# All eight tiles of the way back from the experts are summed by TensorE with diagonal weights

**Profiler page.** One profiled execution on the slowest core, in us unless ns is written; L12 is line 12 of the kernel. 1 busy time (PEld: TensorE's weight loads), 2 busy tenths in 40 slices (PEclk: granted clock), 3 DMA queues, 4 the chain that ended last, 5 costly groups with the idle time before them and its releaser, 6 DMA issues.

```text
span 634.0 us, 11095 instructions
## 1 busy us (share of the span) xinstructions
PE 553.6 (87%) x3413; PEld 477.1 (75%) x3413; DVE 360.4 (57%) x986; ACT 233.4 (37%) x601; POOL 269.5 (43%) x257
## 2 busy tenths in 40 slices
PE   8899885199989999669898778899999999999994
PEld 4666575088878988446543477799999999999994
DVE  4636786536664445627989576755444444444445
ACT  4645443145545665135020124233323232323234
POOL 3474124778987977502777610004041331404000
PEclk9979997589989999879898697899999999999998
DMA  8999891355766676300000420000120202000001
GB/s 254 376 387 385 287 310 59 116 174 174 226 209 190 192 249 186 100 0 2 0 0 1 149 75 1 2 1 21 56 76 1 75 0 74 0 0 0 0 0 67
DMA packets 58605, 70.93 MB, mean 112 GB/s; under 512 B 5681, under 2 KB 53570, under 8 KB 58562
## 3 DMA queue, kind: packets, MB, share of 16 engines
q10 hardware_dynamic: 35968, 35.26, 16.7%
q1 hardware_dynamic: 19234, 26.18, 13.1%
q0 software_dynamic: 3360, 8.93, 4.5%
HBM read 36.02 MB, written 34.34 MB: 111 GB/s over the span
## 4 chain that ended last, share of the span: by engine, by line
PE 61%; DVE 11%; POOL 8%; issue 5%; DMA 4%; ACT 3%; ACTq 0%; POOLq 0%; DVEq 0%
PE PS L1769 44%; POOL FA L731 4%; PE PS L2063 3%; DMA FA<-xg 3%; POOL xg L661 3%; DVE FA L1723 2%; DVE PS L1705 2%; PE PS L2192 2%; PE PS L1844 1%; PE PS L1866 1%; PE PS L2088 1%; PE PS L2204 1%; PE PS L2112 1%; PE PS L1993 1%; PE PS L2006 1%
## 5 line engine op out<-in xcount | busy, mean ns | idle before, releaser
L1769 PE MATMUL PS<-EW,XH 128*128 128x384 f32 (+3 forms) x764 | 215.1, 363 | 6.9 <-DVE SQ L1484 3.1
L1769 PEld LDWEIGHTS PS<-EW,XH 128*128 128x128 f32 x764 | 131.3, 192 | 12.1 <-DVE SQ L1484 3.4
L1484 DVE SCALAR_TENSOR_TENSOR SQ<-SIL,CW,PS 128x96 f32<-128x96 f32 x256 | 68.9, 311 | 116.6 <-ACT SIL L917 115.8
L1769 PE MATMUL PS<-EW,XL 128*128 128x384 f32 (+3 forms) x382 | 133.9, 351 | 0.0
L1769 PE MATMUL PS<-EW,EHH 128*128 128x256 f32 (+1 forms) x476 | 102.5, 290 | 0.2
L917 ACT ACTIVATE SIL<-PS 128x192 f32<-128x192 f32 x128 | 42.6, 332 | 158.0 <-PE PS L1769 158.0
L1769 PE MATMUL PS<-EW,EHL 128*128 128x256 f32 (+1 forms) x286 | 80.4, 281 | 0.0
L1769 PEld LDWEIGHTS PS<-EW,EHH 128*128 128x128 f32 (+1 forms) x476 | 78.6, 189 | 1.5 <-issue 0.8
L628 POOL TENSOR_TENSOR round_mark<-round_mark 128x1 f32<-128x1 f32 x10 | 1.9, 194 | 175.5 <-PE PS L1769 168.2
L1769 PEld LDWEIGHTS PS<-EW,XL 128*128 128x128 f32 x382 | 73.2, 192 | 2.1
L755 POOL TENSOR_TENSOR FA<-FA,QT 128x1024 f32<-128x1024 f32 (+1 forms) x16 | 37.4, 2339 | 43.7 <-DVE FA L1723 43.6
(11 more groups left out here) (369 smaller groups left out, 1041.3 us busy)
## 6 DMA issues: line engine op xcount, KB each, us to landing
xg<-EQ ACTq DMA_DIRECT2D x1, 16384.0 KB, 61.3
EG<-in_gateup SPq DMA_DIRECT2D x16, 448.0 KB, 4.2
yg<-EQ ACTq DMA_DIRECT2D x1, 6016.0 KB, 19.9
FA<-xg ACTq DMA_DIRECT2D x47, 128.0 KB, 2.8
yg<-FA ACTq DMA_DIRECT2D x47, 128.0 KB, 3.0
ED<-in_down SPq DMA_DIRECT2D x16, 224.0 KB, 4.7
EG<-in_gateup SPq DMA_DIRECT2D x4, 768.0 KB, 4.4
FA<-in_gateup SPq DMA_DIRECT2D x4, 768.0 KB, 4.7
```

The costliest lines, as they stand in the source:

```text
L1484: ins = dve.scalar_tensor_tensor(out=HH[:, pos % 2, h:h + W], in0=SIL[:, s, j * W:(j + 1) * W], scalar=c, in1=bank(s)[:, I + j * W:I + (j ...
L1769: ins = pe.matmul(o, l, r, start=start and i == 0, stop=stop and i == n - 1, skip_group_check=True)
```

**Old kernel.**

| | before |
|---|---|
| time, median of 3 runs | 638.34 us (633.19 to 642.66) |
| time of the profiled execution | 636.15 us |
| its span | 634.0 us |
| TensorE busy | 553.6 us (87%) |
| DVE busy | 360.4 us (57%) |
| ScalarE busy | 233.4 us (37%) |
| GpSimd busy | 269.5 us (43%) |

**Task.**

```python
sel = jnp.take_along_axis(out, top_idx[..., None], axis=2)
return jnp.sum(sel * top_w[..., None], axis=2)          # 4 picks per token
...
x = _layernorm(x + _L0_ffn_ref(x, ...), axis=-1)
```

**Patch.**

`DIAG` now holds 32 diagonals, in place of 16; the 16 new ones lie in `OGATE[:, 4:8]` and `HC[:, 4:8]`, which are free at that time. ScalarE makes them two in an iteration from iteration 24 on, where it made them from 30 on. TensorE sums all four pairs: pair 0 as soon as the expert loop ends, and each next pair ahead of the transposes of the one before it. DVE's multiply-adds are gone; it reads all statistics from PSUM, and scales pairs 0 and 2 from PSUM.

```diff
-        DIAG = dict(zip(itertools.product((2, 3, 6, 7), range(TOP0)), diagonals))
+        DIAG = dict(zip(itertools.product(range(NT), range(TOP0)), diagonals))
...
-        DIAG_AT = 30
+        DIAG_AT = 24
...
-                def weigh(t):
-
-                    dve.wait_ge(back_ld[t], 16 * TOP0)
-                    for k in range(TOP0):
-                        ins = dve.scalar_tensor_tensor(out=XB[:, t, :], in0=BACK[t][:, k, :],
-                                                       scalar=t2[:, t, k:k + 1], in1=XB[:, t, :], op0=ALU.mult,
-                                                       op1=ALU.add)
...
-                            dve.tensor_scalar(dst[:, t, :], XB[:, t, :], mv[:, t, 0:1], rstd[:, t:t + 1], ALU.subtract,
+                            dve.tensor_scalar(dst[:, t, :], pair_bank(t), mv[:, t, 0:1], rstd[:, t:t + 1], ALU.subtract,
...
-                    dve.wait_ge(pair_sum, p // 2 + 1)
+                    dve.wait_ge(pair_sum, p + 1)
...
-                for p in range(0, NT // 2, 2):
-                    weigh(2 * p)
-                    if p > 0:
-                        scale(p - 1)
-                    stats = weigh(2 * p + 1)
-                    if p > 0:
-                        low(p - 1)
-                    ch.need(stats)
-                    variance(p)
-                    stats = pair_stats(p + 1)
-                    scale(p)
-                    ch.need(stats)
-                    variance(p + 1)
-                    low(p)
-                scale(NT // 2 - 1)
+                for p in range(NT // 2):
+                    ch.need(pair_stats(p))
+                    variance(p)
+                    scale(p)
+                    if p > 0:
+                        low(p - 1)
                 low(NT // 2 - 1)
...
-                pe.wait_ge(diag_ready, 2 * TOP0 * (p // 2 + 1))
+                pe.wait_ge(diag_ready, 2 * TOP0 * (p + 1))
...
-                    if between is not None and p == 1:
-                        between()
+                    if between is not None:
+                        between(p)
...
-            pe.wait_ge(y_evac, SLOT_TILES)
-            sum_pair(1)
-            transposes(1, XA, lambda t: wait_x(pe, 1, t), lambda: sum_pair(3))
+            sum_pair(0)
+
+            def next_sums(p):
+
+                if p + 1 < NT // 2:
+                    if p == 1:
+                        pe.wait_ge(y_evac, SLOT_TILES)
+                    sum_pair(p + 1)
+
+            transposes(1, XA, lambda t: wait_x(pe, 1, t), next_sums)
```

More of the change, by code:

```diff
@@ L214, in build_kernel @@
         MX, NML = WW[:, 0, 0:S], WW[:, 1, 0:S]
+        flat = lambda x: x.rearrange("p a c -> p (a c)")
         diagonals = [room[:, c:c + P] for room, n in
-                     ((WW[:].rearrange("p a c -> p (a c)"), 9), (ATF[:].rearrange("p a t c -> p (a t c)"), 4), (AS, 2))
+                     ((flat(OGATE[:, 4:8, :]), 8), (flat(HC[:, 4:8, :]), 8), (flat(WW[:]), 9),
+                      (ATF[:].rearrange("p a t c -> p (a t c)"), 4), (AS, 2))
                      for c in range(0, n * P, P)] + [NL[:, P:2 * P]]
-        DIAG = dict(zip(itertools.product((2, 3, 6, 7), range(TOP0)), diagonals))
+        DIAG = dict(zip(itertools.product(range(NT), range(TOP0)), diagonals))
         st = sb("st", [P, NT, 6])
@@ L386, in build_kernel @@
         y_evac = sem("y_evac")
-        back_used = sem("back_used")
         diag_ready = sem("diag_ready")
```

**Outcome.** The kernel now needs 0.93% less time.

The changed kernel takes 630.1 us (median of 16 runs, 625.73 to 633.73) against 636.3 us before (16 runs, 633.08 to 642.66): a ratio of 0.9907, 95% interval 0.9884 to 0.993, or 4.5 to 7.4 us less. The profiled execution took 629.71 us, its span is 627.6 us, where it was 634.0 us.

A forecast was written before the change was run, and what follows sets the result against it. One chain before the second attention was taken to bound: gathered rows land, tiles are summed, normalised and turned, then projections start. 638.3 - 4 gives 634 us, diagonals' 0.3 us offset by shorter idle time; 8 in 10 between 628.5 and 638.5.

The forecast's parts named there:

- the base: Whole kernel: the time before the change, 638.3 us, from which 4 us were taken to give 634 us.
- TensorE's sums at 0.43 + 1.73 us a tile: After the expert loop: a tile costs TensorE 2.16 us at the better pace, eight tiles 17.3 us, beginning at about 252.3.
- the last sum at about 270.6 us: End of TensorE's eight sums, with about 1 us of transposes between them: the same end as before, no gain there.
- the gain of about 4 us behind them: Between last sum and 278.00 us: one pair left to scale, turn and split, not two; 7.5 us halved to 3.7 us.
- the last transposes at about 274 us: Before the second attention's projections: the last transposes come at about 274 us, 4 us earlier than before.
- the opening one: Before the second attention: four in-order DVE sums, 2.04 us each, the fourth starting only at 266.86; some 8 us leave DVE.
- What comes behind it: Rest of the program after the last transposes: moves with them, 4 us earlier.
- The 16 further diagonals: ScalarE in the expert loop, where TensorE is the limit: 0.69 us per two diagonals, 0.3 us allowed in all.
- The 0.3 us that TensorE's shorter idle time was to give back: TensorE's shorter idle time: gives back as much as the 0.3 us allowed for the further diagonals.
- The prediction's way to a slower kernel: TensorE's sums at tile 6's 3.39 us: eight tiles 30 us, end 10 us later, near 645 us; over 2% slower: 0.03.

**Why the prediction came out as it did.**

The prediction was 634 us, from 4 us saved off 638.3 us, with 628.5 to 638.5 us as its range; 630.1 us were measured, and 6.2 us saved (4.5 to 7.4). Two of the 3.9 us between forecast and time come from the base: 638.3 us was the median of three runs, and sixteen gave 636.3 us.

What held: TensorE's sums at 0.43 + 1.73 us a tile, back to back from the end of the expert loop, with the last sum at about 270.6 us (270.60 us in the first trace; in two later traces a gather held the sums up by about a microsecond), hence no gain in the sums themselves; the gain of about 4 us behind them, because there only one pair was left to be normalised, turned and split (3.10 us, forecast 3.7 us; 7.52 us before); the last transposes at about 274 us (273.70 us).

Main cause. What shortened the path from the expert loop to the last transposes is the new order of the work, and not that DVE lost its sums. In the kernel before, TensorE turned pair 1 only behind its sum of pair 3; the high part of pair 1 on ScalarE, its low part on DVE and the end of pair 2's statistics hung on that, in this order, so that two pairs were unfinished when the last sum was done. In the new order TensorE turns pair 1 ahead of the sum of pair 3, and DVE ends pair 2's statistics ahead of pair 1's low part. With the new order alone, and four sums left on DVE, the stretch behind the last sum fell from 7.5 to 3.10 us, the same as with the whole change. With all sums on TensorE and the order of before that stretch was 7.96 us and the kernel gained nothing: 1.0009 of the time before (0.9976 to 1.0041). How much of it belongs to TensorE's order and how much to that of DVE was not separated.

In time the order alone gave about half of the gain: it ran in 0.9956 of the time before (0.9923 to 0.999), the whole change in 0.9907 (0.9884 to 0.993). The rest goes with a higher clock granted to TensorE over the whole execution, 0.944 on average against 0.937 with the order alone; between executions of a like clock, 0.937 to 0.943, the two differ by 0.9 us on average, less than they scatter. Whether it is the sums on TensorE that bring the higher clock was not shown.

The Trainium skill, on the page "PSUM — Partial Sum Buffer", section "Engine vs sequencer instructions", says that the queues of ScalarE, VectorE and GpSimd are strictly first in, first out, and that matmuls start and complete in program order. The trace agrees: with the sums on TensorE in the order of before, tile pair 1 was scaled by 269.73 us and its transposes still waited for the end of the last sum, at 272.14 us.

The step that failed is the opening one: that the four sums on DVE, 2.04 us each and in order with its other work, hold the path up, the fourth starting as late as 266.86 us. In that trace of the kernel before, the chain came to the last sum by a gather that landed at 264.89 us and TensorE's sums behind it, with none of DVE's sums on it. DVE had its fourth sum and the statistics on it behind it at 269.36 us and then sat idle for 2.23 us, until 271.58 us, waiting for the high part of pair 1. With the new order and DVE's sums left in place, the path from the expert loop to the last transposes took 20.82 us, and 22.16 us in another trace, with twelve products put into idle time of TensorE that do nothing for the result; the three traces of the changed kernel have 21.27 to 22.58 us. Nor did taking the sums off DVE bring the last sum forward: it ended 17.72 us behind the expert loop with four sums on DVE and the new order, and 18.17 to 19.48 us behind it in the changed kernel. So the prediction had the right half, one unfinished pair in place of two, and gave the wrong reason for it. DVE's sums have little room, though: with the order alone DVE was 0.67 us ahead of TensorE's last sum, and in the trace with the twelve products its sums of pair 2 did come on the path.

The size was short as well: 4 us forecast, 6.2 us measured. In the traces, the stretch from the expert loop to the last transposes is 3.4 us shorter on average (25.4 us in two traces before, 22.05 us in three after; the first pair of traces gives 4.4 us). What comes behind it, which the prediction took to move along unchanged, took 356.0 us in both traces before and 353.9, 353.1 and 355.6 us after. Most of the difference goes with the clock granted to TensorE in the attention scan: 46.42 us at a mean clock of 0.96 and 0.95 in two traces of the changed kernel, 48.71 us at 0.89 in the third, 48.82 us at 0.89 in both before. At the head of the scan the same 94 products took 19.5 us at 0.91 in the first trace before and 18.0 us at 1.00 in the first trace after. The third trace shows that the change does not bring the better clock each time. Whether it brings it more often is open: three of the four traces with all sums on TensorE have the short scan (46.42 us twice, and 46.54 us in the order of before), and none of the four with sums left on DVE (48.70 to 48.82 us).

The Trainium skill, on the page "TensorE: Matmul & The Clock Gate", section "What's actually happening", says that the gate's watch runs freely and isn't set anew when a kernel starts, so that the same kernel can meet it at another point. The two lengths of the same scan in three traces of one kernel, 46.42 and 48.71 us, would fit this; that this is their cause was not shown.

Two smaller terms. The 16 further diagonals were put at 0.3 us; the loop's end moved between 249.17 and 256.83 us from one execution of the changed kernel to another, so a cost of that size can't be read. The 0.3 us that TensorE's shorter idle time was to give back did not come in the first projections, right behind the stretch: they took 6.37 us, and 6.41 us before, at a granted clock of 0.73 in both. The prediction's way to a slower kernel, all eight tiles at 3.39 us and not at 1.73 us for the eight products of the picks, did not come up (by its own numbers, 30 us in place of 17.3 us, it would have cost 13 us and not the 10 us it put). That pace had fallen into a stretch of the kernel before in which TensorE, busy for 3.05 of the 6.16 us ahead, was granted 0.59 and then 0.55 of its speed, the lower of its two levels (1.2 GHz) for most of the time, and with the sums back to back the clock was 1.00 throughout in the first trace, the upper one (2.4 GHz).

**What to carry to other kernels.**

When a change moves work to another engine and has to reorder the streams for it, run the new order with the work left where it was: here that alone shortened the path as much as the whole change, and gave about half of the gain in time. Read what stands behind the last shared event (here the last sum), item by item: a step of an earlier tile found there, such as the low part of pair 1, could have run while the engines waited. A single trace that gains more than the stretch of the change explains wants a second and a third before the surplus is put down to the change, and executions of a like clock set side by side.

**What was not expected of the hardware.**

The same instructions of the attention scan took 46.42 us in two executions of the changed kernel and 48.71 us in a third, with TensorE's mean granted clock at 0.96, 0.95 and 0.89. Five microseconds of products that only kept TensorE busy ahead of the last sum raised the clock there from 0.92 to 0.98 and left the scan at 48.70 us.

The gather that the sums waited for landed 2.87 us after its issue in the first trace of the kernel before, and 4.57 and 4.74 us after it in the second and third trace of the changed kernel, where the sums on TensorE stood still for it.
